# 32 count scatters moved into layer 1's dense stage, and the sums cleared on GpSimd in two node updates

## What was changed

Layer 1's dense stage issues 152 scatters in place of 120, and the count pass, which issues what is left, 742 in place of 774. The first two node updates of layer 2 clear the sums with a GpSimd memset per group, after ScalarE's copy of it. The rows of edges that don't fit into `bins` go to one of 32 spare rows per partition in place of one.

```diff
+    IN_FLIGHT = 4 * CPS
...
-    bins = dram("bins", [TRASH + P, RW // 2])
+    bins = dram("bins", [TRASH + IN_FLIGHT * P, RW // 2])
...
+                trash = sb(ctx, "trash", [P, IN_FLIGHT])
...
+                        dve.tensor_scalar(trash[:, :], iota[:, 0:IN_FLIGHT], float(P), spare[:, 0:1], ALU.mult, ALU.add)
...
-                        dve.tensor_scalar(bin_row[:, :], place[:, :], spare[:, 0:1], None, ALU.min).then_inc(place_step, 2)
+                        dve.tensor_tensor(bin_row[:, :].rearrange("p (r k) -> p r k", k=IN_FLIGHT),
+                                          place[:, :].rearrange("p (r k) -> p r k", k=IN_FLIGHT),
+                                          trash[:, :].unsqueeze(1).broadcast_to([P, T // IN_FLIGHT, IN_FLIGHT]),
+                                          ALU.min).then_inc(place_step, 2)
...
+                    if pool_clears:
+                        @block.gpsimd
+                        def _(pool):
+                            for g in range(NG):
+                                pool.wait_ge(staged_ready, g + 1)
+                                pool.sem_inc(clear_turn, 1)
+                                pool.memset(by_block[:, g * GB:(g + 1) * GB, :], 0.0).then_inc(cleared, 1)
+                            pool.wait_ge(cleared, NG)
...
-                                if clear:
+                                if clear and not pool_clears:
...
-                        if clear:
+                        if clear and not pool_clears:
                             act.wait_ge(cleared, NG)
...
-                    scatter_cells(pool, scatter_turn, 120)
+                    scatter_cells(pool, scatter_turn, 152)
...
-                        table=table_l2 if k < 3 else None, clear=k < 3, norm=k == 3)
+                        table=table_l2 if k < 3 else None, clear=k < 3, norm=k == 3, pool_clears=k < 3)
```

More of the change, by code:

```diff
@@ L1396, in residual_pass, with node_update @@
                 clear_used()
-        def node_update(per_group, n_dve, weight=None, table=None, clear=True, norm=False, scatters=0):
+        def node_update(per_group, n_dve, weight=None, table=None, clear=True, norm=False, scatters=0, pool_clears=False):
             n_dve += CENTRE if norm else 0
```

## The program it belongs to

```python
h1 = relu(einsum('ni,rij->nrj', inputs, weight1) + bias1)      # layer 1, dense stage
h2 = einsum('nrj,rjo->nro', h1, weight2)
agg = segment_sum(h2[src, rel_type] * norm, dst)               # layer 1, edge pass
...
def prop(h):                                                    # layer 2
    return segment_sum(w[:, None] * h[row], col, num_segments=n)
tx1 = prop(x)
for k in range(2, 4):
    tx2 = 2.0 * prop(tx1) - tx0
    out = out + tx2 @ weight[k]
    tx0, tx1 = tx1, tx2
...
x = h + agg / clip(tot, 1e-08)                                  # layer 3
return (x - mu) / sqrt(var + LN_EPS) * gamma + beta
```

## Where the time went without the edit

| | before |
|---|---|
| time, median of 3 runs | 10351.04 us |
| profiled execution, its own time | 10348.7 us |
| profiled execution, span | 10346.9 us |
| GpSimd (POOL) busy | 7517.2 us, 73% |
| TensorE (PE) busy | 6014.8 us, 58% |
| VectorE (DVE) busy | 5448.8 us, 53% |
| ScalarE (ACT) busy | 2303.4 us, 22% |
| count scatters (L138), 1024 | 1031.2 us busy, mean 1007 ns |
| TensorE clock granted, mean | 0.681 |

### Profiler output for the unedited kernel

How to read it: one execution, slowest core, us unless ns; L and a number is a source line. 1 busy time by engine, 2 the same in 40 slices (tenths; PEclk the granted TensorE clock), 3 DMA queues, 4 the chain that set the end, 5 groups by cost and what they waited for, 6 DMA issues and landing times. The chain is left out here.

```text
span 10346.9 us, 201388 instructions
## 1 busy us (share of the span) xinstructions
PE 6014.8 (58%) x48262; PEld 4806.6 (46%) x48262; DVE 5448.8 (53%) x22952; ACT 2303.4 (22%) x7603; POOL 7517.2 (73%) x7523
## 2 busy tenths in 40 slices
PE   3444444456554545447672998998996454454444
PEld 2333333344222222236662887887885333333334
DVE  6666666655666666657771222223225444444468
ACT  3555556641000000020000002002003232232210
POOL 5777777776777777777777775775774777777766
PEclk9555555567566666668776998998996555555567
DMA  4444442213333333326662664564663333333345
GB/s 135 139 134 131 130 120 59 60 38 87 65 63 65 62 65 63 65 68 152 152 151 60 184 178 139 177 182 134 181 181 108 105 103 107 104 104 107 102 168 181
DMA packets 896620, 1192.82 MB, mean 115 GB/s; under 512 B 386144, under 2 KB 736174, under 8 KB 883502
## 3 DMA queue, kind: packets, MB, share of 16 engines
q1 hardware_dynamic: 598512, 954.90, 29.9%
q0 software_dynamic: 235520, 180.40, 9.8%
q10 hardware_dynamic: 62496, 56.50, 2.0%
HBM read 897.30 MB, written 293.84 MB: 115 GB/s over the span
## 5 line engine op out<-in xcount | busy, mean ns | idle before, releaser
L511 POOL DMA_INDIRECT gathered_p<-table_l,index_p x3136 | 3101.9, 989 | 984.1 <-issue 905.0
L578 PE MATMUL chunk_sum_p<-onehot_p,gathered_p 128*48 128x128 f32 x6272 | 1395.2, 398 | 1661.3 <-issue 1257.7
L1176 POOL DMA_INDIRECT gathered_p<-table_l,index_p x1632 | 1560.4, 956 | 653.2 <-issue 475.0
L578 PEld LDWEIGHTS chunk_sum_p<-onehot_p,gathered_p 128*48 128x48 f32 x6272 | 1062.1, 184 | 2059.0 <-issue 1513.6
L2095 POOL DMA_INDIRECT bins<-binned_p,row_index_p x1568 | 1526.5, 974 | 520.7 <-issue 462.8
L1207 PE MATMUL block_sum_p<-parts_p,counts_p 128*128 128x144 bf16 x19992 | 1325.1, 230 | 0.0
L1207 PEld LDWEIGHTS block_sum_p<-parts_p,counts_p 128*128 128x128 fp8e4 x19992 | 1287.4, 100 | 42.4 <-issue 42.4
L138 POOL DMA_INDIRECT cells<-count_p,cell_index_p x1024 | 1031.2, 1007 | 345.1 <-issue 239.7
L2113 PE MATMUL hid_ps_p<-attr_t_p,filter_w_p 80*96 80x256 f32 x784 | 425.6, 647 | 956.9 <-DMA attr_t_p<-in_ea_t 956.9
L1265 DVE TENSOR_TENSOR accT_p<-accT_p,chunk_sum_p 48x128 f32 x408 | 114.2, 280 | 1367.5 <-PE chunk_sum_p L1197 1318.6
L1010 PE MATMUL pairs_p<-window_p,turned_hot_p 128*128 128x119 f32 x3136 | 517.3, 324 | 310.6 <-DVE turned_hot_p L1068 310.5
(11 more groups left out here) (270 smaller groups left out, 10283.0 us busy)
## 6 DMA issues: line engine op xcount, KB each, us to landing
counts_p<-cells SPq DMA_DIRECT2D x408, 784.0 KB
cells<-zero_cells_row_p SPq DMA_DIRECT2D x68, 1568.0 KB
line_p<-in_dst_lines SPq DMA_DIRECT2D x392, 256.0 KB
dst_b_p<-in_dst_lines SPq DMA_DIRECT2D x98, 1024.0 KB
gathered_p<-table_l,index_p POOLq DMA_INDIRECT x4768
bins<-zero_cells_row_p SPq DMA_DIRECT2D x98, 777.0 KB
bin_p<-bins SPq DMA_DIRECT2D x98, 777.0 KB, 5.2
attr_p<-in_attr SPq DMA_DIRECT2D x98, 384.0 KB
```

The lines of the kernel that those rows point to most:

```text
L511: pool.indirect_dma_start(gathered[c][:, j, :], None, table, bass.IndirectOffsetOnAxis(ap=index[c // HC][:, t:t + 1], axis=0),).then_inc(r ...
L578: mm = pe.matmul(chunk_sum[c % PB][0:F, 0:WIN], gathered[c][:, j, 0:F], onehot[c % OH][:, j, :], start=(j == 0), stop=(j == 3))
L1176: pool.indirect_dma_start(gathered[c][:, j, :], None, table_l2, bass.IndirectOffsetOnAxis(ap=index[c // HC][:, t:t + 1], axis=0),).then_in ...
```

## On the chip

Run time stayed within half a per cent, down by 0.42%.

| | before | after |
|---|---|---|
| time, median | 10351.04 us | 10307.49 us |
| lowest and highest of 7 | 10340.81 to 10357.69 us | 10298.01 to 10316.61 us |
| ratio, 95% interval | | 0.9958 (0.9946 to 0.9969) |
| profiled execution, time and span | 10348.7 and 10346.9 us | 10301.1 and 10299.2 us |

What follows compares the result with a forecast made beforehand. GpSimd was taken to end the count pass last, ScalarE's copy and clear to pace layer 2's first two node updates. Scatters -40.4, dense stage +1.5, updates -9: -48 us from 10351 gives 10303 us, range 10290 to 10318.

Steps and rivals of the forecast that it cites:

- The count pass gives 32 x 1.263 = 40.4 us: Count pass, where GpSimd is last: 32 fewer scatters at 1.263 us each take 40.4 us off.
- The sum stopped at the last scatter: End of count pass: the sum counted -40.4 us for scatters, with no term for what follows the last one.
- The dense stage costs 1.5 us, since GpSimd comes in level with VectorE's store: Layer 1's dense stage: GpSimd's last scatter ends at 2436.45, about level with VectorE's store and stage end; 1.5 us charged.
- The clears on GpSimd give 4.7 us per update, since TensorE then sets the pace at 3.30 us a group: Layer 2's first two node updates: TensorE no longer waits 0.36 us per group; 4.7 us per update, 9 for two.
- The second update is like the first: Layer 2's second node update: assumed to gain the first's 4.7 us, making 9 for two.
- GpSimd clears a group in 0.75 us: Layer 2's first two node updates: GpSimd clears 896 columns in 0.75 us, far below a group's time.
- The new minimum over the rows of trash destinations is free: VectorE before layer 2: the new minimum falls in its idle room; no time charged.
- The forecast slower end: Dense stage: added scatters meet table stores, 3.8 us each; stage 82 us late, count pass returns 40; about 10393 us.

## Review

### Why the prediction was right in direction and size, and where its steps missed

The main cause of the gain is that GpSimd alone ended the count pass. With 32 of its scatters moved elsewhere, the scatters there ran 40.6 us shorter and the pass 34.5 us shorter; with the scatters moved and the clears left on ScalarE the kernel took 32.5 us less. The second cause is that TensorE no longer waits for ScalarE in the first two node updates of layer 2, 14.6 us by the trace. The forecast was 10303 us, from 10351 - 40.4 + 1.5 - 9; the time was 10307.49.

- *The count pass gives 32 x 1.263 = 40.4 us.* Held for the scatters: they took 1013.3 us before and 972.7 after. VectorE still idles 123 us and ScalarE 140 us before layer 2, so neither came near.
- *The sum stopped at the last scatter.* This step missed. Behind it stands the row DRAIN with which GpSimd's sequencer closes the stage, and everything waits for it. It took 2.66 us before and 8.70 after, so the pass gained 34.5 us and not 40.6. With the scatters moved but the clears left on ScalarE it was 8.703 us again, with the clears moved but the scatters left 2.660 us again: it goes with the split of the scatters, not with chance.
- *The dense stage costs 1.5 us, since GpSimd comes in level with VectorE's store.* Mis-sized: VectorE's pause there grew by 4.1 us (by 5.4 and 3.5 in two other kernels with 152 scatters), and the whole stage by 4.6. The forecast end of the last scatter, 2436.45 us, was 1 us from the real one, 2437.44, and the stage itself had begun 1.1 us later. But the stage doesn't end with the last scatter's row: GpSimd's DRAIN held it until 2441.3, with SyncE ready at 2437.2. With 144 scatters there in place of 152 this cost was gone (VectorE's pause 5.28 us, as before), with 160 the stage took 10.2 us more than with 152.
- *The clears on GpSimd give 4.7 us per update, since TensorE then sets the pace at 3.30 us a group.* The mechanism held, the size didn't: with ScalarE's clear away the first update fell from 58.27 to 49.73 us and the second from 59.95 to 53.91, 14.6 us in all, and the same with the clears moved alone. 3.30 us is the length of 14 matmuls that stand by themselves; 196 in one piece took 42.12 us, 3.01 for 14. The matmuls start every 0.213 us in both; the group that stands alone has 0.10 us more at its first matmul and 0.20 us more at its last. The granted clock was 1.2 GHz (0.50) in the first update before and after, so it isn't the clock. The Trainium skill, "TensorE: Matmul & The Clock Gate", section "Step-by-step: what each phase is for", says that the fill of one matmul overlaps the draining of the one before it, so that a stream costs less for each than a single one; by that rule a pause in front of a group costs more than its own length, and this trace agrees: 0.36 us of waiting went, and 0.64 us per group came back.
- *The second update is like the first.* It gave 6.0 us, not 8.5: with five VectorE operations per group VectorE sets the pace, 3.25 us a group.
- *GpSimd clears a group in 0.75 us.* It took 1.78 us. The 0.75 came from a clear of consecutive elements, and a group's elements lie 98 apart. That cost nothing, since a group lasts 3 us.
- *The new minimum over the rows of trash destinations is free.* It took 1.79 us in place of 1.04 on VectorE, which idles over 100 us at the end of that stage. No run had it alone.

So two misses of opposite sign cancelled in part: the ends of stages took back 10.2 us where 1.5 had been charged, and the updates gave 14.6 where 9 had been counted. That the forecast came within 5 us is luck to that extent. Sum of what the trace shows: -40.6 + 6.1 + 4.1 - 14.6 = -45.0, beside 43.6 measured. The parts on their own gave 32.5 us (scatters) and 9.8 us (clears, interval of the ratio 0.9978 to 0.9997), which add up to 42.3.

The forecast slower end, each added scatter at three times its pitch, didn't come: in the dense stage they started every 1.26 us to the end.

What stays open is what sets the length of the closing DRAIN. For 774, 750, 742 and 734 scatters in the count pass it ended 4.1, 2.1, 10.1 and 9.5 us after the last of them; one more instruction in front of it changed that by less than 0.1 us.

### What to carry to other kernels

When an engine ends a stage alone, moving its work to a stage where it has room gives what that work takes, up to the point where it ends the other stage too. Leave a margin there: the stage ends when the engine's closing DRAIN does, some us behind its last instruction; here 144 scatters cost the dense stage nothing and 152 cost it 4 to 5 us, and 8 more were an even trade (10.2 us more in the dense stage, 11.1 less in the count pass). And price a freed TensorE from matmuls in one piece, not from the length of a group that stands between two waits.

### What the runs showed of the hardware

- Behind scatters by indirect DMA, GpSimd's closing DRAIN ended 1.8 us after the last of them with 120 in the dense stage, 3.9 with 144, 3.8 with 152 and 4.5 with 160; in the count pass it was 9.5 us with 734, 10.1 with 742, 2.1 with 750 and 4.1 with 774. It repeats: 2.660 us long in two kernels with 774 scatters in the count pass, 8.703 in two with 742. It doesn't grow with the number. In the count pass of the kernel after the scatters had landed before it began: GpSimd's last wait for them ended at 5567.5 and the DRAIN started at 5567.8.
- A GpSimd memset of 896 float32 per partition took 1.78 us with elements 98 apart; 12672 consecutive ones took 10.65 us, 0.75 for 896. The Trainium skill, "SBUF — State Buffer", section "Door 1: The DMA port swizzle", says that SBUF has lines of 16 bytes and that each access which crosses to a new line pays a penalty. This trace agrees in direction, with one element per 392 bytes at 2.4 times the price of consecutive ones.
- Float32 matmuls of 96 columns at a granted clock of 0.50 took 3.30 us in a group of 14 with a pause on either side (0.236 us each) and 42.12 us in a row of 196 (0.215 each). Their starts are 0.213 us apart in both; the rest is the first and the last matmul of a piece.
